# Twenty pipeline steps on one core: six turns of a hardware loop over two steps, written out as straight code

## The chip, the cores and the metric

The kernel runs on one core of a Trainium2 chip. The metric is the time on the device, in microseconds (us), of one execution. A profile is one execution recorded by the hardware profiler: its span runs from the first to the last recorded instruction.

## The reference, cut to what matters

Two transformer blocks are applied to 16 independent batches of 100 tokens with 256 features; each batch has its own 361 context rows. Each block is a cross attention with 16 heads of 16 features and then a feed-forward part:

```
x = x + xattn0(layernorm(x), ctx)   # scores for 361 keys; softmax over the 32 highest scores of each row
x = x + moe(layernorm(x))           # 8 experts, the best 2 for each token, plus a shared expert
x = x + xattn1(layernorm(x), ctx)   # rotary positions, full softmax over 361 keys
x = x + ffn(layernorm(x))           # 256x256 product, both sides rounded to a 6-bit grid in blocks of 32
```

The first attention keeps the 32 highest of 361 scores: it takes the eight highest four times over, which is what VectorE is busy with.

## The kernel before, in words

The 16 heads times 100 tokens of one batch are 1600 rows, in 13 tiles of 128 (the last has 64). Work is a software pipeline over batches. A *step* (numbers -1 to 18) handles up to five batches at once, each at another place: `prep` (the batch that comes next: values, keys and queries of the first attention), `att0` (first attention), `mid` (the end of the first attention, the experts, keys and queries of the second), `att1` (second attention) and `tail` (the end of the second attention and the last product). Only steps 3 to 14 have all five; steps -1 to 2 fill the pipeline and 15 to 18 empty it.

Each engine has its own program, written by hand, that runs the steps in order, and a step on each engine is cut into 28 ticks that fix the order of its instructions: TensorE (PE) `scores`, `transposes`, `weighted` and `work`; VectorE (DVE) the top-32 rounds with `side` and `gating` between them; ScalarE (ACT) the exponentials and the copies out of PSUM; GpSimd (POOL) differences, layer norms and products; SyncE (SP) the transfers. Nothing else orders the work: engines meet only at semaphores. The semaphores count up over the whole run, so a wait's number depends on the batch: `Batch.n` gives "so many per batch, times the batch", `Bank.before` gives how many uses of a shared PSUM bank come before this one.

`run_steps` (line 307) is called by all five engines. Steps -1 to 2 are emitted one by one, steps 3 to 14 by a hardware loop of six turns whose body is an odd and an even step, steps 15 to 18 one by one again. In the body a step's number is not known when the program is built: it is a register (`st.i`), so each count that a wait compares with is worked out on the engine's sequencer (multiply, add) and each DRAM address of SP too. The waits helper is line 83, the compare-and-branch at the end of the body is recorded under line 311. Buffers in SBUF alternate by the step's parity, which the body knows, so their addresses are constant there as well.

Names in rows: S0a, S0b and S are score banks, PA, PB and TB other PSUM banks, C the weighted sums; V (written by MAX8) the eight highest, R the scores without those taken, nb the negated maximum, E and ER exponentials, WT their difference; QB and K the queries and keys of an attention.

Of the kernel before, what the change touches and what calls it, by code (L numbers as in the profile page):

```python
# [14 lines left out]
P = 128  # L15
# [35 lines left out]
class Batch:  # L51

    def __init__(self, i, off):
        self.i, self.off, self.par = i, off, off % 2

    def n(self, per_batch, more=0):

        c = self.off * per_batch + more
        return c if self.i is None else self.i * (2 * per_batch) + c  # L60

    def dram(self):
        return self.off if self.i is None else self.i * 2 + self.off

class Step:

    def __init__(self, i, off):
        self.i, self.off = i, off  # L70

    def batch(self, lag):
        b = self.off - lag
        return Batch(self.i, b) if self.i is not None or 0 <= b < BATCH else None

FIRST_STEP, LOOP_FIRST, LOOP_PAIRS, LAST_STEP = -1, 3, 6, 18

def wait(eng, sem, value):  # L80

    if not isinstance(value, int) or value > 0:
        eng.wait_ge(sem, value)

class Bank:
# [5 lines left out]
    def before(self, step, use):  # L92

        n = 0
        lo = LOOP_FIRST if step.i is not None else step.off
        for j in range(FIRST_STEP, lo):
            n += sum(0 <= j - lag < BATCH for _, lag in self.plan)
        for u, lag in self.plan:
            if u == use:
                break  # L100
            n += step.i is not None or 0 <= step.off - lag < BATCH
        if step.i is None:
            return n
        per = len(self.plan)
        return step.i * (2 * per) + (n + (step.off - LOOP_FIRST) * per)

# [13 lines left out]
def attention_ffn_kernel(nc, a, out):  # L120
    with ExitStack() as ctx:
# [185 lines left out]
        def run_steps(eng, step):  # L307

            for j in range(FIRST_STEP, LOOP_FIRST):
                step(Step(None, j))  # L310
            with eng.Fori(1, LOOP_PAIRS + 1) as i:
                step(Step(i, LOOP_FIRST - 2))
                step(Step(i, LOOP_FIRST - 1))
            for j in range(LOOP_FIRST + 2 * LOOP_PAIRS, LAST_STEP + 1):
                step(Step(None, j))

# [37 lines left out]
        def _(sp):  # L354
# [10 lines left out]
            def step(st):  # L365
                first = st.i is None and st.off
                b = st.batch(-1)
                if b:
                    if st.batch(0):

                        before = Step(st.i, st.off - 1)
                        if before.batch(1):
                            A.wait_full(sp, before, "q1")
                        else:
                            B.wait_full(sp, before, "v0_0")
                        settle()
                    sp.dma_start(ctxT[:], a["ctxT"][b.dram()].rearrange("(c p) n -> p c n", p=P)).then_inc(ctx_loaded, 16)

                    wait(sp, x1_ready, b.n(1, -1))
                    settle()  # L380
                    sp.dma_start(X[b.par][:], a["x"][b.dram()]).then_inc(x_loaded, 16)
                if first == FIRST_STEP:
# [5 lines left out]
                    sp.dma_start(WQW[0].rearrange("p (c k) -> p c k", c=KC), a["w_ff"].rearrange("(c p) k -> p c k", p=P)).then_inc(wff_loaded, 16)  # L388
                if first == 0 and st.i is None:

                    for part in range(MOE_STAGES):
                        es = slice((part % 2) * EH, (part % 2) * EH + EH)
                        if part:
                            sp.wait_ge(moe_cast, part)
                        if part < 2:
                            for c in range(KC):
                                sp.dma_start(stage_up[:, c], a["w_up"][c * P:(c + 1) * P, es, :]).then_inc(moe_staged, 16)
                        else:
                            src = a["w_down"][es]
                            for e in range(EH):  # L400
                                sp.dma_start(stage_down[:, e, 0:2, :], src[e, 0:2 * P].rearrange("(c p) n -> p c n", p=P)).then_inc(moe_staged, 16)
                                sp.dma_start(stage_down[0:HCH[2][1], e, 2, :], src[e, 2 * P:HID]).then_inc(moe_staged, 16)
# [8 lines left out]
                if b:  # L411
                    if st.batch(1):

                        B.wait_full(sp, st, "v1_2")
                        settle()
                    sp.dma_start(ctxT1[:], a["ctxT"][b.dram()].rearrange("(c p) n -> p c n", p=P)).then_inc(ctx1_loaded, 16)
                if st.batch(1):
# [6 lines left out]
                if b:  # L424
                    sp.wait_ge(x4_ready, b.n(1, 1))
                    settle()
                    sp.dma_start(out[b.dram()], X4[b.par][:]).then_inc(stored, 16)

# [10 lines left out]
        def _(pe):  # L439
# [81 lines left out]
            def weighted0(st, k):  # L521

                if k == 0:
                    t, b, s = NT - 2, st.batch(1), Step(st.i, st.off - 1)
                else:
                    (t, lag), s = pt0_of(k if k == LAST_AT else k - 1), st
                    b = st.batch(lag)
                if b:
                    if 0 in quads_of(t):
                        wait(pe, cx0_ready, b.n(1))  # L530
                    if t == 0:
                        if not st.batch(1):
                            B.wait_read(pe, Step(st.i, st.off - 1), "v0_0")
                            B.wait_read(pe, Step(st.i, st.off - 1), "v0_2")
                            A.wait_read(pe, Step(st.i, st.off - 1), "v0_1")
                    T.wait_read(pe, s, ("pt0", t))
                    weighted(b, t, C0, PT0, V0, c0_full)

            def weighted1(st, t):
                b = st.batch(2)  # L540
                if b:
                    if 0 in quads_of(t):
                        wait(pe, cx1_ready, b.n(1))
                    if t == 0:
                        if not st.batch(1):
                            A.wait_read(pe, Step(st.i, st.off - 1), "v1_1")
                            B.wait_read(pe, Step(st.i, st.off - 1), "v1_2")
                    T.wait_read(pe, st, ("pt1", t))
# [15 lines left out]
            def expert_up(st, u):  # L564

                if u == 0:
                    A.wait_read(pe, st, "xeT0")
                    if st.i is None and st.off == 1:
                        pe.wait_ge(moe_cast, MOE_STAGES)
# [18 lines left out]
            def work(st, k):  # L588

                prep, att0, mid, att1, tail = (st.batch(x) for x in (-1, 0, 1, 2, 3))  # L590
                if mid:
                    if k == 0:
                        if st.i is None and st.off == 1:
                            pe.wait_ge(late_loaded, 16 * N_LATE)
# [37 lines left out]
                if prep:  # L632
                    if k == 10:
                        if st.i is None and st.off == FIRST_STEP:
                            pe.wait_ge(early_loaded, 16 * len(EARLY))
                        pe.wait_ge(ctx_loaded, prep.n(16, 16))
                        values(A, PA, st, "v0_1", "wv0", 1, ctxT).then_inc(A.full, 1)
                    if k == 11:
                        if st.i is None and st.off == FIRST_STEP:
                            pe.wait_ge(early_loaded, 16 * len(EARLY))  # L640
# [59 lines left out]
            def step(st):  # L700
                prep, att0, mid, att1, tail = (st.batch(x) for x in (-1, 0, 1, 2, 3))
                if st.i is None and st.off == 1:

# [5 lines left out]
                    last.then_inc(wff_full, 1)  # L709
                if st.i is None and st.off == 2:  # L710
                    pe.wait_ge(wff_ready, 1)
# [44 lines left out]
        def _(act):  # L756
# [40 lines left out]
            def work(st, k):  # L797
# [76 lines left out]
                if tail and k == 25:  # L874
                    read_tokens(B, PB, st, "xqT", XNT[3])
                if st.i is None and st.off == 0 and k in (3, 7, 11, 15):

# [9 lines left out]
                    last.then_inc(moe_cast, 1)  # L887
                if st.i is None and st.off == 1 and k == 1:
                    act.wait_ge(wff_full, 1)
# [10 lines left out]
            def step(st):  # L900
                prep, att0, mid, att1, tail = (st.batch(x) for x in (-1, 0, 1, 2, 3))
                if st.i is None and st.off == 0:
                    act.wait_ge(late_loaded, 16 * N_LATE)
# [26 lines left out]
        def _(dve):  # L930
# [32 lines left out]
            def side(st, h):  # L963
# [74 lines left out]
                if att1 and h % 4 == 3 and h // 4 < NT:  # L1038
# [3 lines left out]
                    nc.vector.tensor_reduce(nb1[0:n, t:t + 1], s1_bank(st, t)[0:n, 0:KEYS], AX.X, ALU.max, negate=True).then_inc(nb1_ready, 1)  # L1042
                if st.i is None and st.off == 0:

# [115 lines left out]
        def _(gp):  # L1160
# [45 lines left out]
            def step(st):  # L1206
                prep, att0, mid, att1, tail = (st.batch(x) for x in (-1, 0, 1, 2, 3))
                for k in range(TICKS):
# [10 lines left out]
                    if k == 0 and mid:  # L1219
                        difference(mid, NT - 1, Step(st.i, st.off - 1))  # L1220
                    if k >= 4 and k % 4 < 2 and att0:
                        t = 2 * (k // 4 - 1) + k % 4

                        if t == 0 and mid:
                            T.wait_full(gp, Step(st.i, st.off - 1), ("pt0", NT - 2))
                        if t == 1 and mid:
# [51 lines left out]
                    if prep:  # L1278
# [8 lines left out]
                        if k == 15:  # L1287

                            gp.wait_ge(xn_ready[0], prep.n(1, 1))
                            if st.i is None and st.off == FIRST_STEP:  # L1290
                                gp.wait_ge(late_loaded, 16 * N_LATE)
                            nc.gpsimd.tensor_tensor(X[prep.par][:, :], X[prep.par][:, :], bo0[:, :], ALU.add).then_inc(xb_ready, 1)
                    if st.i is None and st.off == 0:
                        if k == 2:
# [66 lines left out]
```

## Time and profile before

| what | value |
|---|---|
| median of three runs | 1223.5 us (1222.07 to 1224.62) |
| the profiled execution | 1223.95 us |
| its span | 1221.9 us |
| granted TensorE clock, mean over the span | 0.956 of full speed |
| busy share: PE, DVE, ACT, POOL | 83%, 83%, 62%, 62% |
| share of the chain that ended last: PE, issue, DVE, ACT, POOL | 63%, 10%, 10%, 8%, 6% |

The chain is followed back from the last instruction, at each piece to what released it. "Issue" in it is time in which an engine waited for nothing that the profile shows as work or as a transfer. Register, branch and semaphore instructions are recorded but are not counted as busy; an engine's sequencer has a q behind the engine's name (DVEq; PEldq for TensorE).

### The profile page before, as it was taken

Reading aid. Unit: us, or ns where it says so; the run is one execution under the profiler, and the core shown is the slowest. Engines: PE = TensorE matmul, PEld = TensorE weight load, DVE = VectorE, ACT = ScalarE, POOL = GpSimd, SP = SyncE. Lnnn points to the kernel's source line nnn. Section 1 sums busy time; section 2 is a strip of 40 time slices with the busy share of each in tenths; the row PEclk is TensorE's granted clock in tenths of the full one; section 3 lists DMA queues with packets and bytes.
Section 4 is the critical chain, followed back from the end, with each engine's and each line's share of the span. In section 5 each row is a group of like instructions: output and inputs, shape, how many; then the busy total and the mean of one; then the engine's idle time right before and its main releaser. Section 6 shows DMA issues by size and latency. Waiting matters only on the chain.

```text
span 1221.9 us, 28583 instructions
## 1 busy us (share of the span) xinstructions
PE 1018.1 (83%) x8388; PEld 698.7 (57%) x8388; DVE 1018.9 (83%) x3185; ACT 752.4 (62%) x1690; POOL 757.4 (62%) x1096
## 2 busy tenths in 40 slices
PE   4567889898988989799888989889898988988874
PEld 2335556565655656465665656566565656565642
DVE  2888988999979898899979899798979999896333
ACT  1554657576756667576665757566675767675641
POOL 3635645675757757576765767476675758575551
PEclk9688999999999999999999999899999999999986
DMA  6400000001000000100000010000000010000000
GB/s 199 148 21 28 17 19 27 17 14 36 15 22 29 20 17 17 34 14 20 29 22 17 17 33 14 22 29 21 28 17 22 14 36 14 8 26 8 14 8 7
DMA packets 25869, 34.17 MB, mean 28 GB/s; under 512 B 3395, under 2 KB 23147, under 8 KB 25707
## 3 DMA queue, kind: packets, MB, share of 16 engines
q1 hardware_dynamic: 25706, 32.18, 8.7%
q8 instruction: 81, 1.33, 0.5%
q14 instruction: 82, 0.66, 0.2%
HBM read 22.97 MB, written 1.64 MB: 20 GB/s over the span
## 4 chain that ended last, share of the span: by engine, by line
PE 63%; issue 10%; DVE 10%; ACT 8%; POOL 6%; DMA 1%; SPq 0%; DVEq 0%; ACTq 0%; POOLq 0%; another core or an unknown queue 0%
PE PA L441 16%; PE PB L441 12%; PE S L441 9%; PE TB L478 9%; PE C L441 6%; PE S0a L441 5%; PE S0b L441 5%; DVE V L1112 4%; DVE R L1133 3%; ACT E L922 2%; POOL WT L1204 2%; ACT XE L851 2%; ACT PT L760 1%; POOL QB L1190 1%; ACT XNT L760 1%
## 5 line engine op out<-in xcount | busy, mean ns | idle before, releaser
L1133 DVE MATCH_REPLACE8 R<-V,R 128x361 f32<-128x361 f32 (+1 forms) x624 | 318.6, 517 | 0.0
L1112 DVE MAX8 V<-R 128x8 f32<-128x361 f32 (+1 forms) x624 | 300.3, 518 | 2.5
L1204 POOL TENSOR_TENSOR WT<-E,ER 128x361 f32<-128x361 f32 (+1 forms) x208 | 197.5, 954 | 124.8 <-ACT ER L782 93.6
L760 ACT ACTIVATE PT<-TB 128x384 f32<-128x384 f32 (+1 forms) x416 | 198.4, 477 | 94.6 <-PE TB L478 93.4
L441 PE MATMUL S<-K,QB 128*128 128x361 f32 (+1 forms) x424 | 169.2, 488 | 11.4 <-POOL K L1248 5.6
L1042 DVE TENSOR_REDUCE nb<-S 128x1 f32<-128x361 f32 (+1 forms) x196 | 101.4, 517 | 81.8 <-PE S L441 81.8
L1218 POOL TENSOR_SCALAR nb<-V 128x1 f32<-128x1 f32 (+1 forms) x208 | 37.7, 190 | 160.2 <-DVE V L1112 151.7
L478 PE MATMUL TB<-ident_sb,WT 128*128 128x128 f32 (+1 forms) x624 | 105.2, 278 | 36.5 <-POOL WT L1204 36.0
L782 ACT ACTIVATE ER<-R,nb 128x361 f32<-128x361 f32 (+1 forms) x208 | 122.9, 595 | 14.8 <-issue 13.6
L478 PE MATMUL TB<-ident_sb,E 128*128 128x128 f32 (+1 forms) x624 | 106.6, 280 | 25.4 <-ACT E L922 23.4
L922 ACT ACTIVATE E<-S,nb 128x361 f32<-128x361 f32 (+1 forms) x196 | 110.3, 563 | 19.6 <-DVE nb L1042 18.0
L478 PEld LDWEIGHTS TB<-ident_sb,WT 128*128 128x128 f32 (+1 forms) x624 | 72.9, 143 | 68.9 <-issue 40.7
L441 PE MATMUL S0a<-K,QB 128*128 128x361 f32 x248 | 103.4, 505 | 5.9 <-ACT E L898 5.5
L478 PEld LDWEIGHTS TB<-ident_sb,E 128*128 128x128 f32 (+1 forms) x624 | 70.4, 142 | 64.3 <-ACT E L922 25.9
L441 PE MATMUL C<-PT,V 128*17 128x100 f32 (+1 forms) x3072 | 92.5, 254 | 5.7 <-ACT PT L760 5.6
L441 PE MATMUL S0b<-K,QB 128*128 128x361 f32 x224 | 92.2, 500 | 1.8 <-ACT E L898 1.0
L441 PE MATMUL PA<-wv_sb,ctxT 128*128 128x256 f32 x192 | 57.3, 424 | 32.0 <-issue 16.5
L1179 POOL TENSOR_SCALAR rstd<-mv 100x1 f32<-100x1 f32 x64 | 15.1, 235 | 107.3 <-DVE mv L952 106.1
L441 PEld LDWEIGHTS S<-K,QB 128*128 128x128 f32 (+1 forms) x424 | 65.8, 191 | 24.0 <-issue 10.0
L898 ACT ACTIVATE E<-S0a,nb 128x361 f32<-128x361 f32 (+1 forms) x104 | 58.5, 563 | 32.4 <-POOL nb L1218 19.0
L441 PEld LDWEIGHTS C<-PT,V 128*17 128x17 f32 (+1 forms) x3072 | 62.1, 98 | 28.5 <-issue 13.6
L1112 DVE MAX8 V<-S0b 128x8 f32<-128x361 f32 (+1 forms) x104 | 54.6, 525 | 20.7 <-issue 15.0
(165 smaller groups left out, 2198.8 us busy)
## 6 DMA issues: line engine op xcount, KB each, us to landing
ctxT<-in_ctxT SPq DMA_DIRECT2D x32, 361.0 KB, 3.2
KS<-KP SPq DMA_DIRECT2D x32, 180.5 KB, 2.1
PT<-in_w_up SPq DMA_DIRECT2D x4, 704.0 KB, 5.9
PT<-in_w_down SPq DMA_DIRECT2D x8, 256.0 KB, 3.8
Xin<-in_x SPq DMA_DIRECT2D x16, 100.0 KB
QR<-QR SPq DMA_DIRECT2D x32, 50.0 KB, 1.8
out<-X SPq DMA_DIRECT2D x16, 100.0 KB
PT<-in_w_down SPq DMA_DIRECT2D x8, 96.0 KB, 4.0
```

The lines of the kernel that those rows point to most:

```text
L441: return nc.tensor.matmul(o, l, r, start=start, stop=stop)
L478: last = nc.tensor.transpose(TB[:, c * P:c * P + n], src[0:n, c * P:(c + 1) * P], ident[0:n, 0:n])
L760: last = nc.scalar.activation(dst, src, func if bias is None else ACT.Identity, **({} if bias is None else {"bias": bias}))
L782: nc.scalar.activation(ER[alt(b, t)][0:n, :], r_of(t)[0:n, :], ACT.Exp, bias=nb0_of(t)).then_inc(er_ready, 1)
L851: last = nc.scalar.activation(XE[:, e, :], XN[1][:, :], ACT.Copy, scale=gates[:, e:e + 1])
L898: nc.scalar.activation(E[q][0:n, :], S0[q][0:n, 0:KEYS], ACT.Exp, bias=nb0_of(t)).then_inc(e0_ready, 1)
L922: nc.scalar.activation(E1[q][0:n, 0:KEYS], s1_bank(st, t)[0:n, 0:KEYS], ACT.Exp, bias=nb1[0:n, t:t + 1]).then_inc(e1_ready, 1)
L1042: nc.vector.tensor_reduce(nb1[0:n, t:t + 1], s1_bank(st, t)[0:n, 0:KEYS], AX.X, ALU.max, negate=True).then_inc(nb1_ready, 1)
L1112: ins = nc.vector.max(out=V8[0:n, q, r, :], in_=src)
L1133: ins = nc.vector.match_replace(out=r_of(t)[0:n, :], in_to_replace=V8[0:n, q, r, :], in_values=src, imm_value=GONE)
L1204: nc.gpsimd.tensor_tensor(WT[q][0:n, 0:KEYS], E[q][0:n, :], ER[q][0:n, :], ALU.subtract).then_inc(w0_ready, 1)
L1218: nc.gpsimd.tensor_scalar(nb0_of(t), V8[0:n, q, 0, 0:1], -1.0, 1.0, ALU.mult, ALU.mult).then_inc(nb0_ready, 1)
```

## The change

`run_steps` emits all twenty steps one by one. `Batch` and `Step` lose their register, so every count in a wait and every DRAM address is a number that is known when the program is built, and the branches on "outside the loop" (`st.i is None`) go. No operation on data is added, taken away or put in another place of an engine's order; the two steps of the body are in the program six times where they were there once.

```diff
 class Batch:
-    def __init__(self, i, off):
-        self.i, self.off, self.par = i, off, off % 2
+    def __init__(self, off):
+        self.off, self.par = off, off % 2
     def n(self, per_batch, more=0):
-        c = self.off * per_batch + more
-        return c if self.i is None else self.i * (2 * per_batch) + c
+        return self.off * per_batch + more
...
     def before(self, step, use):
         n = 0
-        lo = LOOP_FIRST if step.i is not None else step.off
-        for j in range(FIRST_STEP, lo):
+        for j in range(FIRST_STEP, step.off):
             n += sum(0 <= j - lag < BATCH for _, lag in self.plan)
         for u, lag in self.plan:
             if u == use:
                 break
-            n += step.i is not None or 0 <= step.off - lag < BATCH
-        if step.i is None:
-            return n
-        per = len(self.plan)
-        return step.i * (2 * per) + (n + (step.off - LOOP_FIRST) * per)
+            n += 0 <= step.off - lag < BATCH
+        return n
...
         def run_steps(eng, step):
-            for j in range(FIRST_STEP, LOOP_FIRST):
-                step(Step(None, j))
-            with eng.Fori(1, LOOP_PAIRS + 1) as i:
-                step(Step(i, LOOP_FIRST - 2))
-                step(Step(i, LOOP_FIRST - 1))
-            for j in range(LOOP_FIRST + 2 * LOOP_PAIRS, LAST_STEP + 1):
-                step(Step(None, j))
+            for j in range(FIRST_STEP, LAST_STEP + 1):
+                step(Step(j))
...
-                    sp.dma_start(ctxT[:], a["ctxT"][b.dram()].rearrange("(c p) n -> p c n", p=P)).then_inc(ctx_loaded, 16)
+                    sp.dma_start(ctxT[:], a["ctxT"][b.off].rearrange("(c p) n -> p c n", p=P)).then_inc(ctx_loaded, 16)
```

Two places show what an engine's program becomes. First VectorE before, from the semaphore clear that ends step 2 into the loop's body (whose top is an odd step); the waits that a row holds stand in brackets, and a register operation can hold one itself:

```order
268 L1149 ISA [waits dve_chain]
269 L311 UNCONDITIONAL_BRANCH
270 L311 ISA
271 L83 REGISTER_ALU [waits s0_full]
272 L1112 MAX V<-S0b 128x8 [waits nb0_ready]
273 L1104 REGISTER_ALU
274 L83 REGISTER_ALU [waits s0_full]
275 L1112 MAX V<-S0a 128x8 [waits nb0_ready]
276 L83 REGISTER_ALU [waits v1_ready]
277 L1133 MATCH_REPLACE R<-V,S0b 128x361 [waits er_ready]
```

And VectorE now, between step 4 and step 5, where the jump back to the body's top stood:

```order
489 L1120 MATCH_REPLACE R<-V,R 64x361 [waits bank_b_read,dve_chain]
490 L1136 ISA [waits dve_chain]
491 L1099 MAX V<-S0b 128x8 [waits s0_full,nb0_ready]
492 L1099 MAX V<-S0a 128x8 [waits s0_full,nb0_ready]
493 L1120 MATCH_REPLACE R<-V,S0b 128x361 [waits v1_ready,er_ready]
494 L1120 MATCH_REPLACE R<-V,S0a 128x361 [waits v1_ready,er_ready]
```

The same operations with the same waits follow each other, without branch and register operations. Second TensorE before, at the end of the body, where it jumps back to its first row:

```order
582 L478 MATMUL TB<-ident_sb,WT 128x128 x3
583 L441 MATMUL C<-PT,V_0 17x100 x12
584 L311 REGISTER_ALU
585 L311 COMPARE_AND_BRANCH
```

And TensorE now, at the same place between step 4 and step 5 (the C product, then the first product of the next step):

```order
497 L465 MATMUL TB<-ident_sb,WT 128x128 x3
498 L428 MATMUL C<-PT,V_1 17x100 x12
499 L428 MATMUL PA<-wv_sb,ctxT 128x256 x2
500 L428 MATMUL S<-K,QB_0 128x361
```

The jump between the two steps is gone, and the next step's products stand right behind.

## Rows read from the trace of the kernel before

**Rows 1.** The page: span, then busy time, share and instructions of each engine.

```profile
span 1221.9 us, 28583 instructions
PE 1018.1 (83%) x8388; PEld 698.7 (57%) x8388; DVE 1018.9 (83%) x3185; ACT 752.4 (62%) x1690; POOL 757.4 (62%) x1096
```

**Rows 2.** The page: the chain that ended last, shares of the span by engine.

```profile
PE 63%; issue 10%; DVE 10%; ACT 8%; POOL 6%; DMA 1%; SPq 0%; DVEq 0%; ACTq 0%; POOLq 0%; another core or an unknown queue 0%
```

**Rows 3.** The chain in order of time: start, length (us), what (x: instructions).

```profile
240.43 1.43 PE PA L441 x12
308.77 1.43 PE PA L441 x12
351.96 3.12 issue
380.67 1.43 PE PA L441 x12
...
729.50 1.43 PE PA L441 x12
...
772.69 3.32 issue
...
802.92 1.43 PE PA L441 x12
...
943.54 1.43 PE PA L441 x12
...
1011.87 1.43 PE PA L441 x12
...
1080.07 1.42 PE PA L441 x12
```

**Rows 4.** Waits: engine, output, line <- released by: us in total, times, longest.

```profile
PE PA L441 <- issue: 16.5, 5, 3.5
DVE V L1112 <- issue: 15.0, 5, 3.1
```

**Rows 5.** Line 311, the loop's own instructions: times, ns min/median/max, first and last start.

```profile
L311 DVEq COMPARE_BRANCH  x6: 55/63/63, 351.0 to 1054.1; - x6
...
L311 PEldq COMPARE_BRANCH  x6: 79/3532/3810, 351.4 to 1054.5; - x6
```

**Rows 6.** DMA queues from 350 to 357 us: packets, MB, share.

```profile
q8 instruction: 2, 0.03, 1.9%
q14 instruction: 4, 0.03, 1.5%
```

**Rows 7.** Windows: length, busy (instructions) by engine, granted TensorE clock, DMA share, GB/s.

```profile
355.10:359.70 4.60, 4.60 (x12) 3.02 (x13) 4.59 (x14) 1.47 (x4) 1.99 (x4) 0.63 0.02 5
...
776.00:780.60 4.60, 4.59 (x9) 3.18 (x10) 4.13 (x12) 1.23 (x3) 1.83 (x4) 0.50 0.01 4
```

**Rows 8.** The chain at a step's start inside the body, 565 to 568 us.

```profile
565.66 1.52 POOL QB L1190
567.18 0.91 POOL K L1248
```

**Rows 9.** Windows, DVE alone: the first four tiles of step 14 and of step 15.

```profile
986.15:1005.47 19.32, 19.24 (x64) 1.00 0.11 31
1054.40:1073.73 19.33, 19.31 (x63) 1.00 0.02 6
```

**Rows 10.** Lines 83 and 943, sequencers: register operations (TensorE), wait instructions (VectorE).

```profile
L83 PEldq ALU_OP  x834: 32/32/42, 217.0 to 1052.9; - x167
...
L943 DVEq EVENT_SEMAPHORE  x624: 21/50/50, 23.3 to 1113.2; - x156
```

**Rows 11.** The page: queues that fetch instructions, whole span.

```profile
q8 instruction: 81, 1.33, 0.5%
q14 instruction: 82, 0.66, 0.2%
```

More of the change, by code:

```diff
@@ L51, with __init__ @@
 class Batch:
-    def __init__(self, i, off):
-        self.i, self.off, self.par = i, off, off % 2
+    def __init__(self, off):
+        self.off, self.par = off, off % 2
     def n(self, per_batch, more=0):
-        c = self.off * per_batch + more
-        return c if self.i is None else self.i * (2 * per_batch) + c
-    def dram(self):
-        return self.off if self.i is None else self.i * 2 + self.off
+        return self.off * per_batch + more
 class Step:
-    def __init__(self, i, off):
-        self.i, self.off = i, off
+    def __init__(self, off):
+        self.off = off
     def batch(self, lag):
         b = self.off - lag
-        return Batch(self.i, b) if self.i is not None or 0 <= b < BATCH else None
-FIRST_STEP, LOOP_FIRST, LOOP_PAIRS, LAST_STEP = -1, 3, 6, 18
+        return Batch(b) if 0 <= b < BATCH else None
+FIRST_STEP, LAST_STEP = -1, 18
 def wait(eng, sem, value):
-    if not isinstance(value, int) or value > 0:
+    if value > 0:
         eng.wait_ge(sem, value)
@@ L365, in step @@
             def step(st):
-                first = st.i is None and st.off
+                first = st.off
                 b = st.batch(-1)
@@ L369, in step @@
                     if st.batch(0):
-                        before = Step(st.i, st.off - 1)
+                        before = Step(st.off - 1)
                         if before.batch(1):
@@ L376, in step @@
                         settle()
-                    sp.dma_start(ctxT[:], a["ctxT"][b.dram()].rearrange("(c p) n -> p c n", p=P)).then_inc(ctx_loaded, 16)
+                    sp.dma_start(ctxT[:], a["ctxT"][b.off].rearrange("(c p) n -> p c n", p=P)).then_inc(ctx_loaded, 16)
                     wait(sp, x1_ready, b.n(1, -1))
                     settle()
-                    sp.dma_start(X[b.par][:], a["x"][b.dram()]).then_inc(x_loaded, 16)
+                    sp.dma_start(X[b.par][:], a["x"][b.off]).then_inc(x_loaded, 16)
                 if first == FIRST_STEP:
@@ L388, in step @@
                     sp.dma_start(WQW[0].rearrange("p (c k) -> p c k", c=KC), a["w_ff"].rearrange("(c p) k -> p c k", p=P)).then_inc(wff_loaded, 16)
-                if first == 0 and st.i is None:
+                if first == 0:
                     for part in range(MOE_STAGES):
@@ L415, in step @@
                         settle()
-                    sp.dma_start(ctxT1[:], a["ctxT"][b.dram()].rearrange("(c p) n -> p c n", p=P)).then_inc(ctx1_loaded, 16)
+                    sp.dma_start(ctxT1[:], a["ctxT"][b.off].rearrange("(c p) n -> p c n", p=P)).then_inc(ctx1_loaded, 16)
                 if st.batch(1):
@@ L426, in step @@
                     settle()
-                    sp.dma_start(out[b.dram()], X4[b.par][:]).then_inc(stored, 16)
+                    sp.dma_start(out[b.off], X4[b.par][:]).then_inc(stored, 16)
             for name, dst in EARLY:
@@ L523, in weighted0 @@
                 if k == 0:
-                    t, b, s = NT - 2, st.batch(1), Step(st.i, st.off - 1)
+                    t, b, s = NT - 2, st.batch(1), Step(st.off - 1)
                 else:
@@ L532, in weighted0 @@
                         if not st.batch(1):
-                            B.wait_read(pe, Step(st.i, st.off - 1), "v0_0")
-                            B.wait_read(pe, Step(st.i, st.off - 1), "v0_2")
-                            A.wait_read(pe, Step(st.i, st.off - 1), "v0_1")
+                            B.wait_read(pe, Step(st.off - 1), "v0_0")
+                            B.wait_read(pe, Step(st.off - 1), "v0_2")
+                            A.wait_read(pe, Step(st.off - 1), "v0_1")
                     T.wait_read(pe, s, ("pt0", t))
@@ L545, in weighted1 @@
                         if not st.batch(1):
-                            A.wait_read(pe, Step(st.i, st.off - 1), "v1_1")
-                            B.wait_read(pe, Step(st.i, st.off - 1), "v1_2")
+                            A.wait_read(pe, Step(st.off - 1), "v1_1")
+                            B.wait_read(pe, Step(st.off - 1), "v1_2")
                     T.wait_read(pe, st, ("pt1", t))
@@ L567, in expert_up @@
                     A.wait_read(pe, st, "xeT0")
-                    if st.i is None and st.off == 1:
+                    if st.off == 1:
                         pe.wait_ge(moe_cast, MOE_STAGES)
@@ L592, in work @@
                     if k == 0:
-                        if st.i is None and st.off == 1:
+                        if st.off == 1:
                             pe.wait_ge(late_loaded, 16 * N_LATE)
@@ L633, in work @@
                     if k == 10:
-                        if st.i is None and st.off == FIRST_STEP:
+                        if st.off == FIRST_STEP:
                             pe.wait_ge(early_loaded, 16 * len(EARLY))
@@ L638, in work @@
                     if k == 11:
-                        if st.i is None and st.off == FIRST_STEP:
+                        if st.off == FIRST_STEP:
                             pe.wait_ge(early_loaded, 16 * len(EARLY))
@@ L701, in step @@
                 prep, att0, mid, att1, tail = (st.batch(x) for x in (-1, 0, 1, 2, 3))
-                if st.i is None and st.off == 1:
+                if st.off == 1:
                     pe.wait_ge(wff_rounded, 1)
@@ L709, in step @@
                     last.then_inc(wff_full, 1)
-                if st.i is None and st.off == 2:
+                if st.off == 2:
                     pe.wait_ge(wff_ready, 1)
@@ L875, in work @@
                     read_tokens(B, PB, st, "xqT", XNT[3])
-                if st.i is None and st.off == 0 and k in (3, 7, 11, 15):
+                if st.off == 0 and k in (3, 7, 11, 15):
                     part = k // 4
@@ L887, in work @@
                     last.then_inc(moe_cast, 1)
-                if st.i is None and st.off == 1 and k == 1:
+                if st.off == 1 and k == 1:
                     act.wait_ge(wff_full, 1)
@@ L901, in step @@
                 prep, att0, mid, att1, tail = (st.batch(x) for x in (-1, 0, 1, 2, 3))
-                if st.i is None and st.off == 0:
+                if st.off == 0:
                     act.wait_ge(late_loaded, 16 * N_LATE)
@@ L1042, in side @@
                     nc.vector.tensor_reduce(nb1[0:n, t:t + 1], s1_bank(st, t)[0:n, 0:KEYS], AX.X, ALU.max, negate=True).then_inc(nb1_ready, 1)
-                if st.i is None and st.off == 0:
+                if st.off == 0:
                     if h == 2:
@@ L1219, in step @@
                     if k == 0 and mid:
-                        difference(mid, NT - 1, Step(st.i, st.off - 1))
+                        difference(mid, NT - 1, Step(st.off - 1))
                     if k >= 4 and k % 4 < 2 and att0:
@@ L1224, in step @@
                         if t == 0 and mid:
-                            T.wait_full(gp, Step(st.i, st.off - 1), ("pt0", NT - 2))
+                            T.wait_full(gp, Step(st.off - 1), ("pt0", NT - 2))
                         if t == 1 and mid:
@@ L1289, in step @@
                             gp.wait_ge(xn_ready[0], prep.n(1, 1))
-                            if st.i is None and st.off == FIRST_STEP:
+                            if st.off == FIRST_STEP:
                                 gp.wait_ge(late_loaded, 16 * N_LATE)
                             nc.gpsimd.tensor_tensor(X[prep.par][:, :], X[prep.par][:, :], bo0[:, :], ALU.add).then_inc(xb_ready, 1)
-                    if st.i is None and st.off == 0:
+                    if st.off == 0:
                         if k == 2:
```

## The prediction

> **What bounds the kernel now.** I read the head of the page first: over the whole span PE and DVE are each busy 83% [rows 1], so neither is full, and something makes both wait. The shares of the chain say what: PE 63%, and "issue" 10% of the span, some 122 us [rows 2]. So I went to the chain in order of time, where the reader is to see two things [rows 3]. First, a marker that comes once in each step: the twelve products of the shared expert into PA (tick 10). From 240.43 to 308.77 (step 3 to 4) is 68.34 us, from 943.54 to 1011.87 (step 13 to 14) 68.33; these pass from an odd step to an even one inside the loop's body. From 308.77 to 380.67 (step 4 to 5) is 71.90, from 729.50 to 802.92 (step 10 to 11) 73.42; these pass the jump back. Second, in each of the long intervals the chain has one long "issue" piece, 3.12 us at 351.96 and 3.32 at 772.69. The list of waits has them as a group: 16.5 us in five times before PE's first product of a step, and 15.0 in five times before DVE's first MAX8 [rows 4]. Six turns have five jumps back. The loop's own line names the instruction: PE's compare-and-branch lasts 3532 ns in the median of six, and 79 ns at its shortest, whereas DVE's lasts 63 and DVE still starts its next round only 3 us later [rows 5, 4]. Six packets of instructions are fetched in the 7 us around that jump [rows 6]. So: at each jump back PE, DVE and ACT stop together and wait for the start of the body to be fetched.
>
> **The change part by part.**
>
> *The five jumps.* I do not add up stalls, since what is hidden under one comes back when it goes; I compare intervals that pass a step's end with and without a jump, on the same instructions. From 240.43 to 1011.87 [rows 3] are eleven intervals, six without a jump and five with: 771.44 us. Eleven of 68.33 are 751.63. The difference is 19.8 us, 3.96 for each jump. It stands against what one would add up: 16.5 of stall [rows 4], and the clock behind it. In the 4.6 us after the first jump TensorE, which had stood idle for 3.1 us, has a mean granted clock of 0.63, that is partly its lower level of 1.2 GHz and partly 2.4; after the fourth it is 0.50, the lower level throughout [rows 7]. That is 4.6 x 0.37 = 1.7 us of lost full speed, and 2.3 after the fourth, together 4 x 1.7 + 2.3 = 9.1 us, in all 25.6. The 5.8 us between 25.6 and 19.8, 1.2 a jump, are what is late next: at a step's start without a jump the chain goes through POOL's products for the next queries and keys, 1.52 and 0.91 us [rows 8], for behind them waits the negated maximum that ACT's exponential needs; at a jump these run under the stall. That work stays and is inside the 68.33.
>
> Does the steady state hold when no jump ever lets the engines catch up? The trace has one place with two boundaries in a row without a jump taken: 1011.87 to 1080.07, step 14 to 15, where the loop ends, takes 68.20 after the 68.33 before it [rows 3]. Step 15 lacks the batch to come, which has its first work in tick 8, so this interval is nearly a full one.
>
> *The register operations.* In the body a wait's number is worked out before it. PE alone has 834 on line 83, of 32 ns [rows 10]. They run on the sequencer while the engine computes, and cost only where the engine stands still for them. The trace shows the same instructions with them and without: DVE's first four tiles (ticks 0 to 7) take 19.32 us in step 14 (body) and 19.33 in step 15 (straight, constant counts) [rows 9]. So I take nothing for them. Bounds: if none on PE were hidden, 834 x 32 ns = 26.7 us of gain; below nothing, a wait that a register operation of some 32 ns carries moves into a wait instruction of 50 ns as DVE has them [rows 10], 18 ns dearer; at as many places as DVE has such instructions, 624, and none hidden, that is 11 us of loss. The value sits at the nearest row, 0; both ends are kept for the range.
>
> *Constant addresses on SP:* a few register operations before a transfer, of the kind just bounded. A transfer starts when another engine releases its buffer, and SP works the address out beside that engine's work; I take nothing, and no bound of its own.
>
> *Longer code.* Instructions are fetched all along, 81 and 82 packets over the span [rows 11]. Without five times six at the jumps, 71 and 62 are left, at the pace of before, since a body that is fetched anew in each turn costs the same traffic as straight code. I take no cost.
>
> *The sum:* 1223.95 (the profiled execution; 2.05 us of it lie outside the span) - 19.8 = 1204.15. The median of the runs is 0.45 lower, 1203.7 from there. I say 1204.0.
>
> **A rule weighed.** On the chip PE's branch takes 3.5 us when it jumps and 79 ns at the loop's end [rows 5]. The Trainium skill (Advanced Engine Details and Errata, Control Flow Timing) gives a compare-and-branch about 108 ns; by that the five jumps would be worth 0.5 us, and the sum 1223.4. The other rule, on the page Runtime: NRT & Kernel Launch (Instruction fetch mechanics), is that a taken branch to code outside a small window must fetch it first, whereas in straight code the fetch is mostly hidden; it gives no size, and the six packets [rows 6] agree with it.
>
> **The rivals.**
>
> *The stall isn't the jump's* (the change does not remove it). Then only the branch's own 79 ns go, 5 x 0.08 = 0.4 us: 1223.5. For it: DVE's branch is short, yet DVE waits. Against it: the stall comes exactly five times, never at the sixth, untaken branch, and never at the even steps, where the same code runs. The rule of 108 ns, above, would come to this.
>
> *The gain is half given back.* DVE has hardly a rest within a step, 19.24 of 19.32 us busy [rows 9], and a jump gives it and POOL's queue 3 us to catch up. If without these rests every second boundary is as late as before by half, 9.9 us of the 19.8 return: 1214. Against it: the 68.20 after the 68.33 [rows 3].
>
> *The register operations were on the path.* If a third of PE's 26.7 us was exposed, 8.9 more go: 1195. For it: 122 us of "issue" on the chain, 16.5 of them the jumps. Against it: 19.32 and 19.33 [rows 9].
>
> *Slower: straight code waits at its pages.* The mechanism is the stall's own, at another place: each packet of instructions that comes late stops its engine. At a jump six packets cost 3.3 us (16.5 / 5), 0.55 each. If the 133 packets left each cost that, 73 us come for 19.8 that go: 1277. It decides from 19.8 / 133 = 0.15 us a packet. Against it: the packets between jumps are fetched in the body too, and DVE's waits of this kind are the five alone [rows 4].
>
> **How the numbers follow.** A change under 0.2% (2.4 us) can't be told from none in this kernel. The forecast, 1201 to 1207, has 0.71; the gain half given back (1207 to 1215) 0.11; register operations as well (1190 to 1201) 0.10; the stall stays 0.04; slower 0.04. Faster by over 0.2%: 0.71 + 0.11 + 0.10 = 0.92; within it 0.04; slower 0.04. The range 1198 to 1210 holds the forecast, the nearer half of the register case and the nearer third of the half-gain: 0.71 + 0.05 + 0.04 = 0.80. Of the loss by dearer waits (up to 1215) the nearer half lies in it.
>
> **What would show it.** In the new profile the marker of tick 10 comes every 68.2 to 68.4 us from step 3 to 15, odd or even. There is no "issue" piece of 3 us on the chain between steps, and the group of DVE's MAX8 behind "issue" is gone. At every full step's start the chain passes POOL's products for QB and K. The granted clock is 1.00 from step 3 to 14, its mean over the span above 0.956 by some 0.01. The instruction queues carry near 71 and 62 packets. Steps -1 to 2 and 15 to 18 take what they took. I am wrong if the marker's interval is over 69 us without jumps (work was hidden under the stalls), if it is under 67.5 (register operations counted), or if new "issue" pieces stand in the middle of steps (late packets).

## The result and the profile after

The changed kernel takes 1204.05 us (median of four runs, 1201.27 to 1206.67) beside 1224.06 for the kernel before in the same session: a ratio of 0.984 with a 95% interval of 0.982 to 0.986. In a second session, beside other kernels, it took 1202.01 (0.984, 0.982 to 0.987).

The page of the changed kernel, head, clock and queues; it answers to [rows 1, 2, 11]. The long row is the granted clock in 40 slices of the span, in tenths.

```profile
span 1199.2 us, 26006 instructions
PE 1003.0 (84%) x8388; PEld 690.6 (58%) x8388; DVE 1019.4 (85%) x3185; ACT 753.9 (63%) x1690; POOL 758.2 (63%) x1096
...
PEclk9688999999999999999999999999999999999997
...
q8 instruction: 69, 1.13, 0.4%
q14 instruction: 64, 0.52, 0.1%
...
PE 54%; DVE 22%; issue 11%; POOL 6%; ACT 5%; DMA 1%; SPq 0%; POOLq 0%; DVEq 0%; another core or an unknown queue 0%; ACTq 0%
```

The engines do the same work in 22.7 us less span: VectorE's busy time is the same to 0.5 us (1018.9 and 1019.4); PE's is 15 us smaller, since fewer of its products run at the lower clock: behind the jumps [rows 7], and also ahead of step 3 and behind step 15, of which more below. "Issue" still has 11% of the chain. That share is no measure of the stalls: it holds every short gap between two instructions on the chain.

The chain of the changed kernel in order of time (start, length in us, what), the marker of tick 10 as in [rows 3]:

```profile
238.33 1.43 PE PA L428 x12
...
306.64 1.43 PE PA L428 x12
...
374.95 1.43 PE PA L428 x12
...
443.26 1.43 PE PA L428 x12
...
512.03 1.43 PE PA L428 x12
...
580.35 1.43 PE PA L428 x12
...
648.94 1.43 PE PA L428 x12
...
990.52 1.43 PE PA L428 x12
...
1058.83 1.42 PE PA L428 x12
```

Where [rows 3] alternate between 68.3 and 71 to 73 us, ten of the twelve intervals are now 68.31 or 68.32, and the other two 68.77 and 68.59. From step 3 to step 15 it is 820.50 us where it was 839.64: 19.1 of the 22.7 us. The other 3.6 lie outside: 2.1 ahead of the first marker, 1.5 behind the last. Both stretches are straight code in the kernel before too, but for the first ticks of step 3. No "issue" piece over 1.3 us starts on the chain behind 62 us, and the groups of [rows 4] are gone from the list of waits.

What the prediction did not have right is what bounds a step's start. The chain of the changed kernel there, 843 to 851 us:

```profile
842.72 0.87 DVE V L1099 x2
...
844.01 0.59 DVE R L1120 x2
...
845.29 0.52 DVE V L1099
845.81 0.31 DVE stats L935
...
846.54 0.58 DVE R L1120 x2
...
847.72 0.57 POOL rstd L1168
...
849.71 0.34 POOL nb L1205 x2
850.05 0.92 POOL WT L1191
851.01 0.55 PE TB L465 x3
```

From 826.9 on, the step's first 20 us, the chain runs through VectorE's top-32 rounds (MAX8 into V, MATCH_REPLACE8 into R) one behind the other, and not through POOL's QB and K as in [rows 8]. Only then, through a layer norm and POOL's product WT, does it come to PE, and from there to the step's end it is mostly on PE (40.0 of 44.2 us). The other full steps look the same, but for one: ahead of the interval of 68.77 the chain passes POOL's K once, at 487.61. So a step has two parts: ticks 0 to 9 bound by VectorE, ticks 10 to 27 by PE. At the seam PE has rests, which matter below.

### The profile page after: what moved, and what is told of

Its sections match the earlier page's. It is cut to its first block, busy times and chain, and to the rows that moved or that the text cites. A ratio compares the mean times of both kernels' runs of the same rounds, so it can differ in the third digit from the quotient of the medians.

```text
span 1199.2 us, 26006 instructions
## 1 busy us (share of the span) xinstructions
PE 1003.0 (84%) x8388; PEld 690.6 (58%) x8388; DVE 1019.4 (85%) x3185; ACT 753.9 (63%) x1690; POOL 758.2 (63%) x1096
## 4 chain that ended last, share of the span: by engine, by line
PE 54%; DVE 22%; issue 11%; POOL 6%; ACT 5%; DMA 1%; SPq 0%; POOLq 0%; DVEq 0%; another core or an unknown queue 0%; ACTq 0%
PE PA L428 13%; PE PB L428 11%; PE TB L465 8%; DVE R L1120 8%; DVE V L1099 8%; PE S L428 7%; PE C L428 5%; PE S0a L428 4%; PE S0b L428 4%; ACT XE L838 2%; POOL WT L1191 2%; DVE nb L1029 2%; DVE stats L935 1%; POOL rstd L1168 1%; POOL XN L1172 1%
## 5 line engine op out<-in xcount | busy, mean ns | idle before, releaser
L428 PE MATMUL S<-K,QB 128*128 128x361 f32 (+1 forms) x424 | 165.7, 479 | 16.9 <-POOL K L1235 13.9
L909 ACT ACTIVATE E<-S,nb 128x361 f32<-128x361 f32 (+1 forms) x196 | 110.4, 563 | 20.6 <-DVE nb L1029 19.1
L885 ACT ACTIVATE E<-S0b,nb 128x361 f32<-128x361 f32 (+1 forms) x104 | 58.6, 564 | 28.4 <-POOL nb L1205 16.1
L428 PE MATMUL PA<-ctxT,wk_sb 128*128 128x361 f32 x192 | 69.2, 483 | 0.7 <-ACT QT L747 0.7
```

The costliest lines, as they stand in the source:

```text
L428: return nc.tensor.matmul(o, l, r, start=start, stop=stop)
L885: nc.scalar.activation(E[q][0:n, :], S0[q][0:n, 0:KEYS], ACT.Exp, bias=nb0_of(t)).then_inc(e0_ready, 1)
L909: nc.scalar.activation(E1[q][0:n, 0:KEYS], s1_bank(st, t)[0:n, 0:KEYS], ACT.Exp, bias=nb1[0:n, t:t + 1]).then_inc(e1_ready, 1)
```

## Experiments

All times are medians; "before" is the kernel before, run beside each on the same chip (1221.2 to 1222.1 us).

**The change again.** The changed kernel itself, without an edit, as the yardstick for those that follow.

> The changed kernel again, beside the three that follow. Theory J (each taken jump costs about 3.96 us, fetching included; register operations and code length cost nothing): 1224 - 19.8 = 1204, ratio 0.984. Theory R (register operations carry part of the gain) and theory L (longer code costs or saves by itself) say nothing else for this kernel; it is what the others are held against.

1202.01 us (1201.02 to 1207.97). In its profile one interval is 69.91, from 922.89 to 992.80, though there is no jump. PE's instructions ahead of it, in the timeline (start, length, engine and line, what, and in brackets the idle time before and who ended it):

```profile
986.01 0.52 PE L465 MATMUL TB<-ident_sb,E 128*128 128x128 f32 x3 [1.27 <-ACT E L909]
...
988.35 0.67 PE L465 MATMUL TB<-ident_sb,WT 128*128 128x128 f32 x3 [0.94 <-POOL WT L1191]
```

The windows around these waits, with the columns of [rows 7]:

```profile
983.00:986.00 3.00, 1.74 (x8) 0.98 (x7) 3.00 (x11) 1.55 (x4) 1.06 (x3) 1.00 0.13 34
988.60:992.00 3.40, 3.40 (x30) 2.05 (x29) 3.40 (x11) 2.00 (x5) 3.12 (x5) 0.51 0.02 5
```

At the seam of ticks 8 and 9 PE waits twice, 2.2 us in all, and behind it the granted clock is 0.51, its lower level of 1.2 GHz. The same two waits stand in every step, and behind the others of this profile the clock stays at 2.4 GHz. So the clock can fall without a jump, and this profile shows nothing by which the one step differs from the others. That falls of this kind make up the spread of this kernel's runs is not shown: the mean clocks listed, 0.965 for the longest run (1207.97) and 0.966 to 0.971 for the others, hardly part them.

**Longer bodies.** The loop kept, with bodies of 4 and 6 steps (two jumps, one jump), and of 12 steps with one turn (none; SP straight, the other engines still with registers). Beside the counts, each has one more semaphore increment, which nobody waits for, in POOL's layer norm (`settle`). The edit for the body of 4, cut:

```diff
-FIRST_STEP, LOOP_FIRST, LOOP_PAIRS, LAST_STEP = -1, 3, 6, 18
+FIRST_STEP, LOOP_FIRST, BODY, TURNS, LAST_STEP = -1, 3, 4, 3, 18
...
-            with eng.Fori(1, LOOP_PAIRS + 1) as i:
-                step(Step(i, LOOP_FIRST - 2))
-                step(Step(i, LOOP_FIRST - 1))
+            with eng.Fori(1, TURNS + 1) as i:
+                for j in range(LOOP_FIRST - BODY, LOOP_FIRST):
+                    step(Step(i, j))
...
                     wait(gp, free[0], free[1])
+                    settle()
```

> The loop's body is four steps, run three times: two taken jumps, register operations as before. J: three jumps fewer, 1224 - 11.9 = 1212. R: 1218 or more. L: not on one line with the loops of two, six and twelve steps.

> The loop's body is six steps, run twice: one taken jump, register operations as before. J: four jumps of 3.96 us fewer than the loop of two steps, 1224 - 15.8 = 1208. R: most of the 1224 stays, 1216 or more. L: not on one line with the others.

> Steps 3 to 14 are the body of a loop of one turn on PE, DVE, ACT and POOL, so no jump is taken, but every wait's number is still worked out from a register (SP has constants). J: as the straight kernel, 1204 within 2 us. R: slower than the straight kernel by the share of the register operations, between 2 and 20 us; 1224 if they were the whole gain.

Two jumps: 1216.82 us (ratio 0.996, 0.994 to 0.998); one: 1214.42 (0.994, 0.992 to 0.996); none: 1209.14 (0.989, 0.986 to 0.991). The chain of the kernel with the body of 4, over its first jump:

```profile
378.23 1.43 PE PA L441 x12
...
446.74 1.43 PE PA L441 x12
...
489.97 3.63 issue
...
520.38 1.43 PE PA L441 x12
...
588.91 1.43 PE PA L441 x12
```

An interval over a jump is 73.64 here, 72.16 at the second, 72.10 in the kernel with one; those without are 68.49 to 68.54. The stall follows the jump and not the step: with one turn there is none. But the medians fit neither theory: J's 1212, 1208 and 1204 are missed by 5, 6 and 5 us, R's 1218 or more and 1216 or more by 1 to 2, and only the kernel of one turn lies in R's range, 7 us above straight code. The three do not come down to 1202. Their clean interval is 0.2 us longer than in straight code, and some intervals without a jump are 70 to 74 us, with the clock at the lower level from the seam of ticks 8 and 9 on, as above. The kernel of one turn:

```profile
445.27 1.43 PE PA L445 x12
...
515.38 1.43 PE PA L445 x12
...
926.54 1.43 PE PA L445 x12
...
998.04 2.73 PE PA L445 x12
...
1071.68 1.42 PE PA L445 x12
```

70.11, 71.50 and 73.64 us; at 998.04 the marker's twelve products themselves take 2.73 us for 1.43.

**Registers or the added instruction?** The 0.2 us could be either's, so the increment was put into straight code alone:

```diff
                     wait(gp, free[0], free[1])
+                    settle()
```

> The straight kernel with one instruction more on POOL at each layer norm, the same that the kernels with bodies of 4, 6 and 12 steps hold: a semaphore increment that nobody waits for, behind the wait for the buffer's release. In those kernels an interval of tick 10's marker without a jump took 68.50 to 68.54 us, also the first one behind a jump, whereas in the kernel before, which has registers but not this instruction, it takes 68.33, as in straight code. Theory: the 0.2 us a step are this instruction's and not the register operations'; then the clean interval here is 68.5 and the median about 2 us above straight code, 1203 to 1206. Rival: the 0.2 us are the register operations', which show only where a body is longer than two steps; then the clean interval is 68.33 and the median 1201 to 1204.

The clean interval is 68.47 us: the increment gives 0.14 of the 0.2, and at most 0.06 us a step is left to the registers. POOL's timeline shows the place, here in the repeat of the straight kernel:

```profile
916.73 0.57 POOL L1168 TENSOR_TENSOR rstd<-rstd,minus_half 100x1 f32<-100x1 f32 x1
917.41 1.23 POOL L1172 TENSOR_SCALAR XN<-X,mv,rstd 100x256 f32<-100x256 f32 x1
```

And the same two instructions in straight code with the increment:

```profile
924.37 0.57 POOL L1168 TENSOR_TENSOR rstd<-rstd,minus_half 100x1 f32<-100x1 f32 x1
925.18 1.24 POOL L1173 TENSOR_SCALAR XN<-X,mv,rstd 100x256 f32<-100x256 f32 x1 [0.24 <-DVE V L1099]
```

From rstd to XN it is 0.81 us for 0.68, at the seam, on the piece of the chain that PE waits for. The median missed what was expected: 1211.24 (0.991, 0.989 to 0.993), 5 us above the upper end. Thirteen times 0.14 is 1.8 us of it; in the profile three intervals (70.04, 70.32, 70.84) hold a fall of the clock at the seam, about 6 us. It has more such falls than straight code without the increment (one and none in two profiles); PE's two waits at the seam are 1.27 and 0.94 us here too, and XN comes 0.13 us later between them. Whether this brings the falls on was not tested. And of the 11.5 us between this profile and the repeat's, 5.8 lie ahead of step 2's marker and behind step 15's, stretches whose length also differs between profiles of kernels that are alike there ("Not foreseen", below).

Held against this kernel, which has the same increment, the longer bodies fall into line: one turn, without a jump, is 2.1 us faster (1209.14), which is within the noise, so the registers cost nothing that shows; one jump is 3.2 us slower, two are 5.6.

**A hint for the branch.** The loop before, whose back edge is announced to the sequencers:

```diff
-            with eng.Fori(1, LOOP_PAIRS + 1) as i:
+            with nc.Fori(1, LOOP_PAIRS + 1, engines=bass.OrderedEngineSet([eng.engine]), hint_back_edge=True) as i:
```

1210.54 us (0.992, 0.990 to 0.994). The loop's line, with the columns of [rows 5]:

```profile
L311 PEldq COMPARE_BRANCH  x6: 88/1934/2242, 350.3 to 1039.7; - x6
```

The list of waits, which answers to [rows 4]:

```profile
PE PA L441 <- issue: 7.6, 5, 2.1
...
DVE V L1112 <- issue: 5.2, 6, 2.7
```

The chain at the first jump and at the loop's exit:

```profile
350.80 2.06 issue
...
1039.43 2.93 issue
```

The taken branch falls from 3532 ns [rows 5] to 1934, PE's stalls from 16.5 us [rows 4] to 7.6. The five intervals over a jump are 69.14, 70.64, 68.74, 70.62 and 68.65: 6.1 us over 68.34 in sum, for 19.8. But the exit, which cost nothing, now has 2.93 us of "issue", and its interval is 70.96 for 68.20. Of 19.8, 8.9 are left, and the time fell by 11.5; theory F's 1207 is missed by 3.5 us, since the pieces at the jumps shrink and do not go. The edit adds one hint instruction per engine and turn (at most 56 ns in the trace) and changes no other, and the fetches move: in the 6 us from each of the five jumps the loop before fetches six packets of instructions (2 on q8, 4 on q14), the hinted loop 3 at the first and 2 at each of the others, and the straight kernel, where the jumps stood, none at three places and 2 at two. So what stalls at a jump is the fetch of its target; rival S, a stall whatever is fetched, would have left 1222 to 1224.

**One engine at a time.** Only PE's program written out, the others in the loop; then the reverse, with `is not`:

```diff
+            if eng is nc.tensor:
+                for j in range(FIRST_STEP, LAST_STEP + 1):
+                    step(Step(None, j))
+                return
```

> TensorE alone is written out; DVE, ACT, POOL and SP keep the loop of two steps. Theory A (the engines stop each by itself, and each stop is on the path, because DVE has no rest in the first ticks of a step): DVE and ACT still lose 3 us at five jumps, little is gained, 1214 to 1222. Rival P (only PE's stall and its slow clock behind it count): 1204 to 1208.

> The other way round: TensorE alone keeps the loop, the other four are written out. Theory A: PE still stops for 3.4 us five times and starts at its lower clock, 1214 to 1222. Rival P: all of the loss stays, 1222 to 1224. If the two halves' gains add up to far less than the 19.8 us of both together, the stalls lie beside each other.

PE straight: 1223.83 us, no difference (1.001, 0.999 to 1.003). PE alone in the loop: 1228.47, slower (1.005, 1.003 to 1.007). Both lie above every range that was expected, A's by 2 and 6 us; what holds is the last sentence, that the two gains add up to far less than 19.8. ACT's wait at the jumps before, which belongs to [rows 4]:

```profile
ACT ER L782 <- issue: 13.6, 5, 2.9
```

The waits with PE straight:

```profile
DVE V L1116 <- issue: 14.5, 5, 3.2
ACT ER L786 <- issue: 12.4, 5, 2.7
```

The waits with PE looping:

```profile
PE PA L445 <- issue: 20.9, 5, 4.4
```

The stalls of the engines lie beside each other: with PE's alone taken away, VectorE's and ACT's are nearly what they were (14.5 for 15.0 us, 12.4 for 13.6), and the chain passes the first jump through VectorE's. With PE looping by itself each of its stalls is 4.2 us instead of 3.3. The five intervals over a jump then sum to 25.9 us over 68.38, against 19.8. The packets follow the engines that jump: in the 6 us from a jump four or five are fetched with PE straight, four of them on q14, and one to three with PE looping, one or two of them on q8. So PE's stall is longer alone although fewer packets are fetched; why stays open.

**A piece moved to the seam.** In straight code, PE's products for the last value columns of block 1, and ACT's copy of them, from tick 13 (bound by PE) to tick 8 (bound by VectorE); the edit, cut to the order of the bank's uses and PE's part (ACT's copy moves in the same way):

```diff
-        plan_b += [("k1a", 1), ("out1", 3), ("out0", 1), ("gate", 1), ("xn0T", -1), ("v1_2", 1), ("xeT1", 1), ("moe", 1),
+        plan_b += [("k1a", 1), ("out1", 3), ("out0", 1), ("v1_2", 1), ("gate", 1), ("xn0T", -1), ("xeT1", 1), ("moe", 1),
...
+                    if k == 8:
+                        values(B, PB, st, "v1_2", "wv1", 2, ctxT1).then_inc(B.full, 1)
...
-                    if k == 13:
-                        values(B, PB, st, "v1_2", "wv1", 2, ctxT1).then_inc(B.full, 1)
...
```

> The straight kernel with one piece of PE's work moved: the last part of the second attention's values (v1_2, 4 matmuls and ACT's copy) from tick 13 to tick 8, where PE stands idle twice for about 1 us in each step of the straight kernel. Theory: ticks 10 to 27 are bound by PE, so up to its 0.76 us a step goes, over 13 steps at most 10 us, 1194 to 1201; and PE is busier in ticks 8 and 9, where the granted clock fell in some executions, so these falls become rarer. Rival: ticks 8 and 9 lie on a chain through DVE, POOL and ACT, which ACT's extra copy there makes longer by 0.4 us a step: 1204 to 1209.

1185.92 us (0.971, 0.969 to 0.973): it beats both kernels, and by more than was expected. The page's head and its chain:

```profile
span 1182.3 us, 26006 instructions
...
PE 43%; DVE 33%; issue 11%; ACT 6%; POOL 5%; DMA 1%; SPq 0%; POOLq 0%; DVEq 0%; another core or an unknown queue 0%; ACTq 0%
```

VectorE's timeline at the first MAX8 of two steps, six steps apart:

```profile
546.87 0.52 DVE L1099 MAX8 V<-S0a 128x8 f32<-128x361 f32 x1
...
950.48 0.52 DVE L1099 MAX8 V<-S0a 128x8 f32<-128x361 f32 x1
```

403.61 / 6 = 67.27 us a step, 1.06 less; over thirteen steps 13.8 of the 16.1 us. VectorE's share of the chain goes from 22% to 33%: the two parts of the step are nearer to balance. At the seam the first of PE's two waits falls from 1.27 to 0.25 us (in the step at 836 us), the second stays at 0.93. Why a step gains 1.06 us, where at most 0.76 was expected, was not tested. From 149 to 1073 us the clock never leaves 2.4 GHz in this profile, and the runs spread over 4.5 us.

**The moved piece in the loop.** The same edit to the kernel before.

> The loop of six turns as before, with one edit: the products of the last two value columns of block 1 (v1_2) and their copy out of PSUM stand in tick 8 and not in tick 13. In straight code this edit took the time from 1202.0 to 1185.9 us. Theory: the price of a jump back (a restart of three engines, 19.8 us for five) and the gain of the moved products are separate, since the one is at the step's start and the other in ticks 8 and 9; then the time is 1222.1 - 16.1 = 1206, 1203 to 1209, and each of the five intervals over a jump is 3.5 to 4.5 us longer than the others. Rival: with less rest left in a step, DVE and POOL hold more of the chain and a jump's rest gives them more back; then the jumps cost less, 2.5 us each, and the time is near 1186 + 12.5 = 1198. Other rival: the slow clock behind a jump falls into the step's part that is bound by TensorE only, or the rest is no longer there to hide POOL's products; then over 4.5 us a jump, 1209 to 1215.

1206.46 us (0.988, 0.985 to 0.991). The chain over its first jump:

```profile
303.85 1.43 PE PA L441 x12
...
346.00 3.58 issue
...
375.17 1.43 PE PA L441 x12
...
442.47 1.43 PE PA L441 x12
```

71.32 us over the jump, 67.30 without; the five sum to 18.3 us over 67.30, 3.7 each, as expected. The straight kernel with the piece is 20.5 us faster, the straight kernel without it 19.2 (1221.18 and 1202.01): the price of the jumps is nearly the same with the piece moved, and the two gains add within the noise. The interval without a jump is 67.30 with registers and 67.27 without.

## Why the prediction was right

*The five jumps, 19.8 us:* right in mechanism and size. On the prediction's own stretch, step 3 to 14, the profile is 19.3 us shorter (752.19 for 771.44), and the pair of kernels with the moved piece gives 20.5. That the stalls and the slow clock must not be added up held too: 25.6 would have been 6 too many. The cause, a fetch at each jump, is shown by the bodies of other lengths, the hint and the packets. The Trainium skill's rule of a fetch at a taken branch (Runtime: NRT & Kernel Launch, Instruction fetch mechanics) agrees with the hinted kernel, whose branch falls from 3532 to 1934 ns. Its compare-and-branch of about 108 ns (Advanced Engine Details and Errata, Control Flow Timing) is near the 79 ns of the branch that is not taken, and does not agree with the 3532 of those that are.

*The 1.2 us a jump given back, by POOL's QB and K:* the name was wrong, and so was the sign built on it, that every full step's chain would pass them. In the straight kernel's steps the chain is in VectorE's rounds from the start, in all but one. VectorE stops for 3.0 us at a jump (15.0 / 5, [rows 4]). Behind the jump at 351.96 the old chain is on PE up to 360.2, with the lower clock in it, and then on VectorE to 367.9. One reading is that an interval loses VectorE's 3.0 us and some 1.0 by which PE hands over late; what gives the 1.2 us back was not tested and stays open. The size was right since it came from intervals, not from that story.

*Does the steady state hold?* Yes: twelve intervals in a row without a jump, 68.31 to 68.77. The gain is not half given back.

*Register operations, 0:* right. 68.53 us in the body of twelve steps against 68.47 in straight code with the same increment, and 67.30 against 67.27: at most 0.06 us a step.

*Longer code, 0:* right. 69 and 64 packets for 71 and 62, and no new "issue" piece.

*The clock:* its mean rose by 0.014 (0.956 to 0.970), near the 0.01 expected. That it is 1.00 in every step held in the profiled run only; the repeat shows a fall in tick 9.

*Not foreseen:* 3.6 us of the profile's gain stand ahead of step 3's marker and behind step 15's; in the repeat of the straight kernel they are 1.6 and 2.6. Nothing shows that the change made them. Of the 2.1 ahead, 1.9 stand already at step 2's marker (171.90 and 170.01), before the loop starts, and behind step 15's marker both kernels are straight code. That last stretch also differs between profiles the other way round: it is 138.6 us in the hinted loop and 139.3 in the repeat of straight code; with the increment 139.0 in the body of twelve steps and 141.9 in straight code. The clock goes with it: the long row's last two slices are 9 and 7 tenths in the five profiles of 138.6 to 140.4 us, and one or both lower in the five of 141.5 to 141.9 (those with the moved piece left out).

*The number itself:* that the median, 1204.05, stands 0.05 us from the forecast is luck, as runs of this kernel spread over 5.4 us. Two are at 1201 to 1202 with a mean clock of 0.970 and 0.972, two at 1206 to 1207 with 0.965 and 0.962; where the clock fell in the latter no profile shows.

## What to carry to other kernels

Price a loop's jump by the interval of a marker that passes it against one that doesn't, on the same instructions; stalls of several engines at one jump lie beside each other, so their sum is too much, and freeing PE alone gained nothing. Where a step alternates between two bounds, work moved from the part that an engine bounds into the part where it rests can gain nearly as much (16.1 us here), and the two gains add. If a loop must stay, the hint on the back edge gave 11.5 of 19.8 us for one argument, and moves part of the price to the exit.

## What the runs showed of the hardware

- TensorE's clock fell to its lower level behind waits of 1.1 to 1.3 and 0.9 us in some steps and not in others of the same kernel, without a jump or a transfer to wait for; in straight code an interval with such a fall is 1.6 to 2.4 us longer, and in the bodies of 6 and 12 steps, where one fall lasted 13 to 15 us and another came in the next step, two intervals are 8 us longer together. A semaphore increment that lengthened POOL's path at that seam by 0.13 us went with three such falls in a profile and 9 us more in the median; that it is their cause is not shown.
- A branch that is announced and not taken costs: 2.93 us of "issue" ahead of VectorE's next round at the loop's exit, where the loop without the hint has no such piece. PE's branch itself is short there in both (88 and 79 ns).
- The packets of instructions fetched in the 6 us from a jump follow the engines that jump: six when all do, four or five with PE straight, one to three with PE alone, two or three with the hint.
- PE's stall at a jump is 3.3 us when all engines jump, and 4.2 when it jumps alone.
